# Gating logits computed once, copied by ScalarE and transposed on TensorE

### What is the reference?

```python
xn = _l2norm(x) * scale * gamma_in
xg = xn.reshape(b, G, g, d)                            # 32 sequences of 256 tokens, 192 features, groups of 64
phi = _l2norm(slots1) * scale                          # 8 experts x 16 slots = 128 slots
logits1 = jnp.einsum('bGgd,esd->bGges', xg, phi)
disp1 = jax.nn.softmax(logits1, axis=2)                # over the 64 tokens of a group
comb1 = jax.nn.softmax(logits1.reshape(b, G, g, E1 * S1), -1)   # over the 128 slots
slots = jnp.einsum('bGgd,bGges->bGesd', xg, disp1)
yn = _l2norm(slots) * scale * gamma2[None, None, :, None, :]
```

### What does the change do?

The logits are computed once, with slots on partitions (LOGT). ScalarE copies them to SBUF (raw_, into the buffers of hb, free by then). VectorE takes the maxima over tokens and subtracts them from that copy. TensorE turns the copy into bank 2 (LT, four transposes in place of the eight matmuls of LOG) for the maxima over slots. The order within the engines changes with it: TensorE does DT and then CT after both halves of SLOTS, where CT stood between the halves; VectorE does disp ahead of comb and both behind yn_(i - 1, 0); ScalarE does raw_(i + 1) first, and disp(i + 1) ahead of comb(i + 1), both behind copy_(i).

```diff
@@ -517,6 +517,7 @@
           ((va[:, :, :, :, :].rearrange("p r b t d -> p (r b t d)")[:, 0:SW], kpf[:, 0:SW]),
            (fs[2][:, :, :, :].rearrange("p r a n -> p (r a n)")[:, 0:SW], kpf[:, SW:2 * SW]))]
     sqj = [kpf[:, 2 * SW + XW * j:2 * SW + XW * (j + 1)] for j in range(2 * GQ - 1)] + [kvT[:, 0, 0:XW]]
+    lraw = [t[:, :, :, :].rearrange("p b r d -> p (b r d)")[:, 0:4 * P] for t in hb]
     xnT = [fs[i][0:F, :, :, :].rearrange("p r a n -> p (r a n)") for i in two]
     first = eT[:, :, :].rearrange("p (t u) n -> p t (u n)", u=2)
     yn = [qp[i][:, :, :, :, :, :].rearrange("p c g r b n -> p (c g r b n)")[:, 0:2 * GQ * D] for i in two]
@@ -530,7 +531,8 @@
     s_hb, s_h2 = sem("hb_ready"), [sem(f"h2_stored{i}") for i in two]
     h_bs, h_mv, h_ve, h_f, h_xc, h_xn = (sem(n) for n in ("h_bs", "h_mv", "h_ve", "h_f", "h_xc", "h_xn"))
     t_mm, t_ev, l_mm, lT_mm = sem("xnT_mm"), sem("xnT_ev"), sem("logits_mm"), sem("logitsT_mm")
-    l_mx, c_sub, d_sub = sem("gate_max"), sem("c_sub"), sem("d_sub")
+    l_ev = sem("logitsT_ev")
+    l_mx, g_sub = sem("gate_max"), sem("gate_sub")
     cT_mm, dT_mm, c_exp, d_exp = sem("cT_mm"), sem("dT_mm"), sem("c_exp"), sem("d_exp")
     sl_mm, sl_sq, sl_r = sem("sl_mm"), sem("sl_sq"), sem("sl_r")
     sl_cp, sl_y = [sem(f"sl_copied{b}") for b in two], sem("sl_y")
@@ -720,33 +722,32 @@
                     ins = tr(bank[c][0:F, t * P:(t + 1) * P], xn[:, 2 * i + t // 2, t % 2, c * F:(c + 1) * F], ident)
             ins.then_inc(t_mm, 1)
 
-        def LOG(i):
+        def LOGT(i):
             pe.wait_ge(t_ev, i + 1)
-            if i == 0:
-                pe.wait_ge(q_exp, NC_ * NI)
-            else:
-                pe.wait_ge(c_exp, i)
-            for t in range(4):
-                for c in two:
-                    ins = mm(bank[2][:, t * P:(t + 1) * P], xnT[i % 2][:, (4 * c + t) * P:(4 * c + t + 1) * P],
-                             phiT[:, c, :], start=c == 0, stop=c == 1)
-            ins.then_inc(l_mm, 1)
-
-        def LOGT(i):
             if i:
                 pe.wait_ge(d_exp, i)
+            else:
+                pe.wait_ge(q_exp, NC_ * NI)
             for c in two:
                 ins = mm(bank[3], phiT[:, c, :], xnT[i % 2][:, 512 * c:512 * c + 512], start=c == 0, stop=c == 1)
             ins.then_inc(lT_mm, 1)
 
+        def LT(i):
+            pe.wait_ge(l_ev, i + 1)
+            if i:
+                pe.wait_ge(c_exp, i)
+            for t in range(4):
+                ins = tr(bank[2][:, t * P:(t + 1) * P], lraw[i % 2][:, t * P:(t + 1) * P], ident)
+            ins.then_inc(l_mm, 1)
+
         def CT(i):
-            pe.wait_ge(c_sub, i + 1)
+            pe.wait_ge(g_sub, 2 * i + 2)
             for t in range(4):
                 ins = tr(bank[2][:, t * P:(t + 1) * P], lc[:, t, :], ident)
             ins.then_inc(cT_mm, 1)
 
         def DT(i):
-            pe.wait_ge(d_sub, i + 1)
+            pe.wait_ge(g_sub, 2 * i + 1)
             for t in range(4):
                 ins = tr(bank[3][:, t * P:(t + 1) * P], ld[:, t, :], ident)
             ins.then_inc(dT_mm, 1)
@@ -771,24 +772,23 @@
             ins.then_inc(sl_mm, 1)
 
         XNT(0)
-        LOG(0)
         LOGT(0)
         XNT(1)
+        LT(0)
+        DT(0)
         CT(0)
-        DT(0)
         for i in range(NI):
             if i + 1 < NI:
-                LOG(i + 1)
+                LOGT(i + 1)
             if i + 2 < NI:
                 XNT(i + 2)
             if i + 1 < NI:
-                LOGT(i + 1)
+                LT(i + 1)
             SLOTS(i, 0)
-            if i + 1 < NI:
-                CT(i + 1)
             SLOTS(i, 1)
             if i + 1 < NI:
                 DT(i + 1)
+                CT(i + 1)
         pe.wait_ge(t_ev, NI)
         for _ in range(60):
             tr(bank[0][:, 0:P], ident, ident)
@@ -891,24 +891,24 @@
             b = bank[2].rearrange("p (t n) -> p t n", t=4)
             dve.wait_ge(l_mm, i + 1)
             v.reduce_max(mx[:, :], b, AX.X).then_inc(l_mx, 1)
-            dve.wait_ge(l_mx, 2 * i + 1)
+            dve.wait_ge(l_mx, 2 * i + 2)
             if i:
                 dve.wait_ge(cT_mm, i)
-            v.tensor_tensor(lc[:, :, :], b, mx[:, :].unsqueeze(2).to_broadcast([P, 4, P]), ALU.subtract).then_inc(c_sub, 1)
+            v.tensor_tensor(lc[:, :, :], b, mx[:, :].unsqueeze(2).to_broadcast([P, 4, P]), ALU.subtract).then_inc(g_sub, 1)
 
         def disp(i):
-            dve.wait_ge(lT_mm, i + 1)
+            raw = [lraw[i % 2][:, b * S:(b + 1) * S].rearrange("p (r q w) -> p r q w", r=R, q=GQ) for b in two]
+            dve.wait_ge(l_ev, i + 1)
             for b in two:
-                ins = v.reduce_max(md[:, b, :], bank[3][:, b * S:(b + 1) * S].rearrange("p (r q w) -> p q r w", r=R, q=GQ), AX.XY)
+                ins = v.reduce_max(md[:, b, :], raw[b].rearrange("p r q w -> p q r w"), AX.XY)
             ins.then_inc(l_mx, 1)
-            dve.wait_ge(l_mx, 2 * i + 2)
+            dve.wait_ge(l_mx, 2 * i + 1)
             if i:
                 dve.wait_ge(dT_mm, i)
             for b in two:
-                ins = v.tensor_tensor(ld[:, 2 * b:2 * b + 2, :].rearrange("p r (q w) -> p r q w", q=GQ),
-                                      bank[3][:, b * S:(b + 1) * S].rearrange("p (r q w) -> p r q w", r=R, q=GQ),
+                ins = v.tensor_tensor(ld[:, 2 * b:2 * b + 2, :].rearrange("p r (q w) -> p r q w", q=GQ), raw[b],
                                       md[:, b, :].unsqueeze(1).unsqueeze(3).to_broadcast([P, R, GQ, 32]), ALU.subtract)
-            ins.then_inc(d_sub, 1)
+            ins.then_inc(g_sub, 1)
 
         def copy_(i):
             dve.wait_ge(sl_mm, 2 * i + 2)
@@ -925,15 +925,14 @@
                                              sr[:, b, place(q):place(q) + 1], g2r[:, :], ALU.mult, ALU.mult)
             ins.then_inc(sl_y, 1)
 
+        disp(0)
         comb(0)
-        disp(0)
         for i in range(NI):
-            if i + 1 < NI:
-                comb(i + 1)
             if i:
                 yn_(i - 1, 0)
             if i + 1 < NI:
                 disp(i + 1)
+                comb(i + 1)
             if i:
                 yn_(i - 1, 1)
             copy_(i)
@@ -1020,9 +1019,17 @@
                 act.wait_ge(q_mm, NC_ * NI)
                 act.wait_ge(k_mm, NC_ * NI)
             if i >= 2:
-                act.wait_ge(l_mm, i - 1)
                 act.wait_ge(lT_mm, i - 1)
             f(xnT[i % 2], pair[0][0:F, :], ACT.Copy).then_inc(t_ev, 1)
+
+        def raw_(i):
+            act.wait_ge(lT_mm, i + 1)
+            if i < 2:
+                act.wait_ge(y_h2, 2 * NI - 2 + 2 * i)
+            else:
+                act.wait_ge(l_mm, i - 1)
+                act.wait_ge(g_sub, 2 * i - 3)
+            f(lraw[i % 2], bank[3], ACT.Copy).then_inc(l_ev, 1)
 
         def comb(i):
             act.wait_ge(cT_mm, i + 1)
@@ -1051,17 +1058,19 @@
             ins.then_inc(sl_sq, 1)
 
         xnT_(0)
+        raw_(0)
         xnT_(1)
+        disp(0)
         comb(0)
-        disp(0)
         for i in range(NI):
+            if i + 1 < NI:
+                raw_(i + 1)
             if i + 2 < NI:
                 xnT_(i + 2)
-            if i + 1 < NI:
-                comb(i + 1)
             copy_(i)
             if i + 1 < NI:
                 disp(i + 1)
+                comb(i + 1)
             ss_(i, 0)
             ss_(i, 1)
```

### What does the profiler show before the change?

How to read it: one execution, slowest core, us unless ns; L and a number is a source line. 1 busy time by engine, 2 the same in 40 slices (tenths; PEclk the granted TensorE clock), 3 DMA queues, 4 the chain that set the end, 5 groups by cost and what they waited for, 6 DMA issues and landing times. The chain is left out here.

```text
span 1493.8 us, 27486 instructions
## 1 busy us (share of the span) xinstructions
PE 1309.4 (88%) x9688; PEld 1084.4 (73%) x9688; DVE 923.9 (62%) x1864; ACT 736.3 (49%) x1536; POOL 477.2 (32%) x391
## 2 busy tenths in 40 slices
PE   4389999999979997799999999999999999998734
PEld 2256666666657766689888888888898898897633
DVE  7627677667778875755556647556565575562234
ACT  5365556555527773564554545544646446453100
POOL 2603344344442222342242332332523323322100
PEclk9999999999999998899999999999999999999977
DMA  2000000000014553152633633625436326237797
GB/s 40 0 1 23 12 22 22 23 12 23 22 50 127 160 159 117 32 140 74 177 93 86 180 84 84 187 74 140 133 84 182 87 73 193 84 102 214 223 293 257
DMA packets 168746, 152.76 MB, mean 102 GB/s; under 512 B 26897, under 2 KB 163186, under 8 KB 168658
## 3 DMA queue, kind: packets, MB, share of 16 engines
q1 hardware_dynamic: 164306, 145.30, 33.6%
q10 hardware_dynamic: 4352, 6.29, 1.1%
HBM read 94.93 MB, written 41.94 MB: 92 GB/s over the span
## 5 line engine op out<-in xcount | busy, mean ns | idle before, releaser
L1953 POOL TENSOR_TENSOR x_w1l<-x_w1r,x_w1h 128x1024 fp32r<-128x1024 f32 x64 | 152.5, 2383 | 245.0 <-ACT x_w1h L1828 245.0
L1899 ACT ACTIVATE x_gl<-pair,x_b1T 128x512 f32<-128x512 f32 x128 | 88.0, 687 | 234.1 <-PE pair L1572 233.9
L1752 DVE SCALAR_TENSOR_TENSOR x_av<-pair,x_b1T,x_gl 128x512 f32<-128x512 f32 x128 | 96.0, 750 | 152.0 <-ACT x_gl L1899 151.4
L1588 PE MATMUL pair<-x_w2r,x_av 128*128 128x192 f32 x1024 | 177.9, 327 | 6.9 <-DVE x_av L1752 6.3
L1588 PEld LDWEIGHTS pair<-x_w2r,x_av 128*128 128x128 f32 x1024 | 166.6, 190 | 9.5 <-DVE x_av L1752 8.0
L1568 PE MATMUL pair<-x_sAh,x_w1h 128*128 128x512 f32 x256 | 111.0, 434 | 10.0 <-POOL x_w1l L1953 7.3
L842 DVE RECIPROCAL a_rden<-a_den 96x512 f32<-96x512 f32 x32 | 107.0, 3344 | 2.7 <-ACT a_den L994 2.7
L1569 PE MATMUL pair<-x_sAl,x_w1h 128*128 128x512 f32 x256 | 100.7, 393 | 0.0
L1570 PE MATMUL pair<-x_sAh,x_w1l 128*128 128x512 f32 x256 | 100.5, 393 | 0.0
L1571 PE MATMUL pair<-x_sB,x_w1h 128*128 128x512 f32 x256 | 100.5, 392 | 0.0
L1572 PE MATMUL pair<-x_sB,x_w1l 128*128 128x512 f32 x256 | 100.3, 392 | 0.0
(11 more groups left out here) (239 smaller groups left out, 3101.7 us busy)
## 6 DMA issues: line engine op xcount, KB each, us to landing
x_w1r<-in_L_ffn_w SPq DMA_DIRECT2D x64, 256.0 KB, 3.1
x_w1r<-in_L_ffn_w SPq DMA_DIRECT2D x128, 128.0 KB, 3.0
yn_d<-a_qp SPq DMA_DIRECT2D x16, 768.0 KB, 3.3
x_w2r<-in_L_ffn_w SPq DMA_DIRECT2D x32, 384.0 KB, 3.3
x_oS<-x_os SPq DMA_DIRECT2D x128, 96.0 KB, 2.2
c_o2b<-o_d SPq DMA_DIRECT2D x16, 768.0 KB, 9.8
arena<-yn_d SPq DMA_DIRECT2D x14, 768.0 KB, 7.5
h_d<-a_h SPq DMA_DIRECT2D x16, 384.0 KB, 2.5
```

Source lines behind the costliest of these rows:

```text
L1588: ins = mm(out, av[:, (NHC * e + h) % (NHC + 2), cols], w2r[e % 2][:, h, :], start=h == 0, stop=h == NHC - 1)
L1752: v.scalar_tensor_tensor(av[:, n % (NHC + 2), :], bank[n % 2][:, :], b1T[:, c:c + 1], gl[n % 2][:, :], ALU.add, ALU.mult).then_inc(u_act, 1)
L1899: f_(gl[n % 2][:, :], bank[2 + n % 2][:, :], ACT.Gelu_apprx_tanh, bias=b1T[:, c:c + 1]).then_inc(u_gl, 1)
L1953: p.tensor_tensor(w1l[j % 2][:, :, :, :].rearrange("p a c n -> p (a c n)"), w1r[j % 2][:, :, :, :].rearrange("p a c n -> p (a c n)"), w1h[ ...
```

### What were the times without the change?

| what | value |
| --- | --- |
| time, median of 3 runs | 1501.61 us (1494.65 to 1502.1) |
| profiled execution, its time | 1495.54 us |
| its span | 1493.8 us |
| PE, DVE, ACT, POOL busy, share of the span | 88%, 62%, 49%, 32% |
| mean granted TensorE clock | 0.975 of full speed |
| gating, 16 steps | about 433 to 566 us of the span |
| ACT copy of slots 128x772 out of PSUM, mean | 812 ns |
| ACT copy of the turned tokens 96x1024, mean | 1009 ns |

### Faster or slower?

The kernel needs nearly the same time, 0.39% more.

The changed kernel takes 1504.46 us (median of 18 runs, 1500.64 to 1506.93); the kernel before, run beside it, 1498.45 us (18 runs, 1493.1 to 1502.24). The ratio is 1.0039, with a 95% interval from 1.0028 to 1.005: slower by 0.4%, or 6.0 us between the medians. The forecast was 1513 us, 12 us slower.

What follows compares the result with a forecast made beforehand. TensorE was taken to bound the gating before, a loop through ScalarE after. Steps growing from 7.4 to about 8.4 us, 15 times, less a few us at the ends, gave +12 us on 1501: 1513 us, range 1497 to 1524.

Steps and rivals of the forecast that it cites:

- the chain that was summed: In the gating, a loop closed by the new order through ScalarE, from the logits copy to the squares: 8.3 to 9.0 us.
- What bounds the step before: In the gating before the change, TensorE: busy 30.00 us of the stretch from 470 to 500 us, ScalarE 22.25.
- the 7.4 us: Length of a gating step before the change, read from two LOGs 14.89 us apart.
- the sum: 15 gating steps growing from 7.4 to about 8.4 us: 15 us, less a few at start and end, so +12 us.
- What is removed and added: Per gating step: LOG's 1.95 us off TensorE, four transposes of 0.66 us onto it, a copy of 0.6 us onto ScalarE.
- The length of the chain through ScalarE: In the gating, logits copy 0.6, LT 0.7, SLOTS 2.2 to 2.9, slots copy 0.8, exponentials 1.2, squares 2.8 us.
- the low end: Gating step of about 8.4 us, from a loop of 8.3 to 9.0, chosen because the clock is full in most of the stretch.
- The upper end: Gating loop of 9.0 us, with SLOTS at 2.9 us, a figure thought probably partly at a lower clock.
- Less a few at the start and end: Over the gating's 15 steps, the growth of 15 us was reduced to +12 us for its start and end.
- The way to the other side: In the gating, ScalarE's handoffs overlap, TensorE stays the bound at about 6.4 us a step: 1487 us; faster by over 0.5%: 0.12.

### Why the prediction came out as it did

The forecast was 1513 us, 12 us slower; measured were 1504.46 against 1498.45 us, 6.0 us slower. The direction was right, the size was twice too large, and the mechanism was half of the one at work: a closed chain of dependent work does hold the step, but the chain that was summed is not the one that sets it.

**Main cause.** The change takes 1.3 us of work a step off TensorE (1.95 us of LOG out, 0.66 us of transposes in), and the time gets longer because the new fixed order within the engines closes two chains of dependent work, either of them longer than the old step of 7.4 us. One goes through VectorE: scale of the slots, disp, comb, the transpose CT, an exponential, four squares, the power on GpSimd, and again the scale. It took 8.03 us in the trace and sets the step. The other goes through ScalarE: copy of the logits, the transposes LT, both halves of SLOTS, copy of the slots, exponentials, eight squares, and again the copy; 7.7 to 7.8 us. TensorE fell from 30.00 busy us in 30 to 23.88. The proof is in two reorderings that leave no work out. With the copy of the logits moved between the squares, which cuts only the ScalarE chain, the scales on VectorE stayed 8.02 to 8.03 us apart, in all steps but one (1503.3 us). With the scale moved behind disp and comb, which cuts only the VectorE chain, the step was 8.41 us (1510.4 us), the ScalarE chain with a wait of 0.60 us more in it. With both moves it fell to 7.2 us on average and the kernel took 1492.4 us, 5.3 us less than the kernel before beside it (1497.67 us). So moving the scale takes 11 us off where the copy is moved already, and moving the copy takes 18 us off where the scale is. The chains, and not the copy or the transposes as work, cost the time. An order of this kind put into the kernel before, with both products kept, cost 8.1 us by itself, though through another chain.

**What bounds the step before: TensorE, right in the main; the 7.4 us came out by luck.** It was read as half of 14.89 us between two LOGs, but the first row was the cut end of a LOG, 14 of its 16 products: it starts at 494.51 us, and the two lie 15.12 us apart. One of the two steps is long, since an exponential waits for a store:

```profile
494.16 0.81 ACT L1043 ACTIVATE arena<-pair 128x772 f32<-128x772 f32 x1
...
501.53 0.60 ACT L1031 ACTIVATE a_qp<-pair 128x512 f32<-128x512 f32 x1 [2.41 <-DMA combT_d<-a_qp]
502.02 0.81 ACT L1043 ACTIVATE arena<-pair 128x772 f32<-128x772 f32 x1
```

Undisturbed steps take 7.29 us, with TensorE busy throughout; three of 13 take 7.6 to 8.2. Over 13 steps both traces of the kernel before give 7.4 us, which is what the sum needed.

**What is removed and added: right.** 1.95 us of LOG out, four transposes of 0.66 us together and a copy of 0.58 us in.

**The length of the chain through ScalarE: too long.** This is the term that was mis-sized. The chain was put at 8.3 to 9.0 us and the step at about 8.4, called the low end; measured were 7.7 to 7.8 us for the chain and 8.01 for the step. The low end added up durations where the chain runs from start to start. The two halves of SLOTS, at 2.2 us in it, a figure that none of its rows shows, take 1.96 us, 2.04 up to the start of the copy behind them; the two exponentials follow each other at 0.48 us where nothing is waited for, so that they take about 1.0 us and not 1.2; the transposes LT (0.7) and the copy of the slots (0.8) take about 0.1 us less each. The upper end came from a row of 2.90 us for SLOTS at the end of the gating, where the granted clock was lower, 0.69 from 555 to 560 us. With the measured 8.0 in place of 8.4, the same sum gives 15 x 0.6 = 9 us; with the chain's own 7.7 it would give 15 x 0.3, under 5 us. That the forecast of the step missed by only 0.4 us is luck in part: the length added to one chain stood in for the other.

**Missed: the chain through VectorE.** The forecast spoke of one chain. The scale of the slots stood ahead of disp before, too; the new order put comb behind both, and comb's exponential, which waits for it, between the copy of the slots and the squares. That brought comb into the chain, with 1.47 us from its start (497.54) to that of CT (499.01); without it the chain would be 6.6 us long, an estimate from 8.03 less 1.47. With it, this is the chain that binds. In the kernel before the scale waited 4.8 us in all for GpSimd's power, after it 30.0 us. The page "PSUM — Partial Sum Buffer" of the Trainium skill, section "Engine vs sequencer instructions", says that the queues of ScalarE, VectorE and GpSimd are strictly first in, first out. By that rule disp cannot pass a scale that waits, and the trace agrees: disp starts only as the last of the four scales ends (496.10), though the copied logits lay ready 0.6 us earlier (495.51).

**"Less a few at the start and end": right for the start, wrong for the end.** Set against the second trace of the kernel before, in which the clock was low at the start as in the trace after: 13 steps 104.1 against 96.2 us, 7.9 us longer; the first copy of slots 2.9 us earlier (450.31 against 453.22), probably since the eight products of LOG no longer stand ahead of it at a low clock; the last two steps 2.4 us longer (15.09 against 12.68), in which the clock was 0.50 from 560 to 565 us, against 0.74 in the kernel before; the close of the block 0.6 us longer. Sum 8.0 us, as the starts of the experts block have it (580.0 and 572.0). From there to the end it is 922.7 against 923.3 us, so that 7.4 us remain between these two spans; the medians differ by 6.0. The last 1.4 us lie within the spread of single runs (1493 to 1502 us before); their cause is not shown.

**The way to the other side: did not happen, and its condition was too weak.** It was that the handoffs overlap and the halves of SLOTS run close, so that TensorE stays the bound, at 6.4 us a step and 1487 us. The halves did run close (1.96 us together), and the step was still 8.03 us, through the chain on VectorE. Once both chains were cut, the undisturbed steps took 6.71 us and the kernel 1492.4 us, but even then TensorE was not the bound: it waits 0.49 us in such a step for an exponential. Another chain sets them, 6.70 us long: LOGT, copy of the logits, LT, SLOTS, copy of the slots, exponential of disp, and again LOGT.

### What carries over to other kernels?

When a change moves work between engines that run in a fixed order, list every closed chain from one step to the next, not only the first that is found, and add up each from start to start of its instructions; where no engine is full, the longest sets the step, and a chain just under it makes a cut of one alone look useless. Put work that feeds the next step ahead of work that only finishes the last one (here the copy of the logits ahead of the last squares, disp and comb ahead of the scales), and look after each move at who now waits for what it was moved in front of. Take a duration for the sum from a stretch with the same granted clock as the one that is forecast, and a distance between two steps from rows that the edge of the window does not cut.

### What did the runs show of the hardware?

The granted clock at the start of the gating differs between executions of the same kernel: 1.00 in one trace of the kernel before from 430 to 445 us, 0.64 to 0.69 in the other, with the same program ahead of it. The experts block starts 2.6 us later in the second. Whoever had compared only the first pair of traces would have read 10.6 us for a difference of 8.0.

Instructions that follow each other on ScalarE overlap: two copies of 128x512 out of PSUM, each recorded with 0.59 us, start 0.48 us apart (497.12 and 497.60). A chain is to be summed by starts. The page "Perfetto Trace Analysis" of the Trainium skill, section "Per-instruction lifecycle: what the profiler-reported window actually captures", says that what the recorded window covers depends on the kind of engine and leaves out phases such as the spreading of semaphores. The trace agrees, with 0.06 us between the recorded end of the second of these copies on ScalarE (498.19) and the start of the transposes that wait for it (498.25).
